# Block-diagonal convolution weights laid by DMA, for a two-layer cross convolution on 8 cores

### What does this kernel compute?

```python
def layer(x, w, qw1, qw2, kw1, kw2, qdd, kdd):      # G = 1, I = 2, M = 16
    ret = einsum('BGMTS,GMN->BGNTS', x, w + eye(16))
    ret += einsum('BGITS,BTGIM->BGMTS', einsum('BGMTS,BTGIM->BGITS', x, qw1), qw2)   # by row
    ret += einsum('BGITS,BSGIM->BGMTS', einsum('BGMTS,BSGIM->BGITS', x, kw1), kw2)   # by column
    ret += x * qdd (by row) + x * kdd (by column)
    return ret
out = layer(layer(x, L0...), L1...)
```

### What was edited?

Blocks are made as before from the factors, but each 16x16 block lands on the diagonal by a DMA from SBUF to SBUF, eight DMAs for a batch (one for each group of 16 partitions), in weight slots that are zeroed once at the start. No engine makes masked copies. W's innermost dimension is now the row or column within half a batch (16 of them), so the 128 weights that a partition gives to one matmul lie 64 bytes apart; a DMA's runs are 1 KB. The rows' blocks of both layers are made in one pass by VectorE at the start, one batch on each group of 16 partitions; the columns' blocks are made by GpSimd. The loads of X are issued by ScalarE, all at the start. After the warm-up matmuls of before (14 instead of 15), TensorE runs 92 more on small parts of the array, before the first real one.

```diff
-        W = sb("W", [P, WEIGHT_SLOTS, BATCH, GROUPS, CH])
+        W = sb("W", [P, WEIGHT_SLOTS, HALVES, GROUPS, CH, HALF])
+        RR = sb("RR", [P, HALVES, RANK, CH, HALF])
+        RL = sb("RL", [P, FACTORS, BATCH])
+        RD = sb("RD", [P, CH, HALF])
+        CR = sb("CR", [P, BATCHES, HALVES, RANK, CH, HALF])
+        CL = sb("CL", [P, LAYERS, FACTORS, COLS])
+        CD = sb("CD", [P, CH, COLS])
...
+                def load_right_of_columns(layer, nth):
+                    if layer:
+                        slot, uses = (BATCHES + nth) % WEIGHT_SLOTS, (BATCHES + nth) // WEIGHT_SLOTS + 1
+                        sp.wait_ge(spread_done[slot], SPREAD * uses)
+                    sp.dma_start(CR[:, nth].rearrange("q h i n t -> q (h i n t)"),
+                                 col_right[layer, nth].unsqueeze(1).broadcast_to([GROUPS, CH, VALUES])
+                                 ).then_inc(col_right_loaded[nth], DMA)
...
+                def wait_free(batch):
+                    if batch == 0:
+                        sp.wait_ge(zeroed_dve, 2)
+                    elif batch == 1:
+                        sp.wait_ge(zeroed_pool, 1)
+                    elif batch == 2:
+                        sp.wait_ge(zeroed_dve, 3)
+                    else:
+                        sp.wait_ge(full, BANKS_BATCH * (batch - WEIGHT_SLOTS + 1))
+                def spread(batch, first, end, signal):
                     step, nth = divmod(batch, BATCHES)
...
+                    for g in range(GROUPS):
+                        here = slice(CH * g, CH * (g + 1))
+                        if STEPS[step] in ("rows0", "rows1"):
+                            at = BATCHES * (step // LAYERS) + nth
+                            made = RR[CH * at:CH * (at + 1), first:end, 0]
+                        else:
+                            made = CR[here, nth, first:end, 0]
+                        sp.dma_start(W[here, batch % WEIGHT_SLOTS, first:end, g].rearrange("q h n t -> q h (n t)"),
+                                     made.rearrange("q h n t -> q h (n t)")).then_inc(signal, DMA)
+                def spread_rows(batch):
+                    wait_free(batch)
+                    spread(batch, 0, HALVES, spread_done[batch % WEIGHT_SLOTS])
+                def spread_columns(batch):
+                    sp.wait_ge(columns_made, batch - BATCHES + 1)
+                    wait_free(batch)
+                    spread(batch, 0, HALVES, spread_done[batch % WEIGHT_SLOTS])
...
+                sp.dma_start(RL[:, :, :].rearrange("q i t -> q (i t)"), row_left).then_inc(row_left_loaded, DMA)
+                for h in range(HALVES):
+                    sp.dma_start(RR[:, h].rearrange("q i n t -> q (i n t)"),
+                                 row_right[h].unsqueeze(1).broadcast_to([LAYERS * BATCHES, CH, VALUES // HALVES])
+                                 ).then_inc(row_right_loaded[h], DMA)
+                sp.wait_ge(rows_made, 1)
+                sp.wait_ge(zeroed_dve, 1)
+                spread(0, 0, 1, first_spread)
+                sp.wait_ge(rows_made, 2)
+                sp.wait_ge(zeroed_dve, 2)
+                spread(0, 1, HALVES, spread_done[0])
+                load_left_of_columns(0)
                 sp.dma_start(WI[:, :, :].rearrange("q l n -> q (l n)"),
                              w.unsqueeze(0).broadcast_to([GROUPS, CH, LAYERS * CH])).then_inc(w_loaded, DMA)
+                spread_rows(1)
+                load_right_of_columns(0, 0)
+                spread_rows(2)
+                load_right_of_columns(0, 1)
+                load_right_of_columns(0, 2)
+                spread_rows(3)
+                load_right_of_columns(0, 3)
+                load_left_of_columns(1)
+                for batch in range(BATCHES, 2 * BATCHES):
+                    spread_columns(batch)
+                    load_right_of_columns(1, batch - BATCHES)
+                for batch in range(2 * BATCHES, 3 * BATCHES):
+                    spread_columns(batch)
+                for batch in range(3 * BATCHES, ALL_BATCHES):
+                    spread_rows(batch)
...
+                nc.gpsimd.memset(W[:, 1].rearrange("q h g n t -> q (h g n t)"), 0.0).then_inc(zeroed_pool, 1)
+                pool.wait_ge(delta_ready, 1)
+                for layer in range(LAYERS):
+                    pool.wait_ge(col_left_loaded[layer], DMA)
+                    pool.wait_ge(w_loaded, DMA)
+                    if layer:
+                        pool.wait_ge(columns_made, BATCHES)
+                    else:
+                        chained(nc.gpsimd.tensor_tensor(WI[:, :, :], WI[:, :, :],
+                                                        delta[:, :].unsqueeze(1).broadcast_to([P, LAYERS, CH]),
+                                                        ALU.add))
+                    for n in range(CH):
+                        steps[0] += 1
+                        nc.gpsimd.tensor_scalar(CD[:, n], CL[:, layer, RANK], delta[:, n:n + 1],
+                                                WI[:, layer, n:n + 1], ALU.mult, ALU.add).then_inc(pool_step, 1)
+                    pool.wait_ge(pool_step, steps[0])
+                    for nth in range(BATCHES):
+                        pool.wait_ge(col_right_loaded[nth], DMA * (layer + 1))
+                        for h in range(HALVES):
+                            at = BATCH * nth + HALF * h
+                            left = CL[:, layer, 0:RANK, at:at + HALF].unsqueeze(2).broadcast_to([P, RANK, CH, HALF])
+                            chained(nc.gpsimd.tensor_tensor(CR[:, nth, h], CR[:, nth, h], left, ALU.mult))
+                        chained(nc.gpsimd.tensor_tensor(CR[:, nth, :, 0], CR[:, nth, :, 0], CR[:, nth, :, 1], ALU.add))
+                        base = CD[:, :, BATCH * nth:BATCH * (nth + 1)].rearrange("q n (h t) -> q h n t", h=HALVES)
+                        nc.gpsimd.tensor_tensor(CR[:, nth, :, 0], CR[:, nth, :, 0], base, ALU.add
+                                                ).then_inc(columns_made, 1)
...
             def _(act):
+                for j in range(CHUNKS):
+                    act.dma_start(X[:, CHUNK2 * j:CHUNK2 * (j + 1)].rearrange("q a s c -> q (a s c)"), x[j]
+                                  ).then_inc(x_loaded[j], DMA)
...
-                    for p in range(GROUPS - share, GROUPS):
-                        nc.scalar.activation(W[:, batch % WEIGHT_SLOTS, first:first + count, p, :],
-                                             R[:, batch % RIGHT_SLOTS, 0, first:first + count], ACT.Copy,
-                                             scale=mask[:, p:p + 1]).then_inc(act_spread, 1)
...
+                def make_rows(h):
+                    shape = [P, CH, HALF]
+                    left = RL[:, :, HALF * h:HALF * (h + 1)]
+                    nc.vector.tensor_tensor(RD[:, :, :], left[:, RANK].unsqueeze(1).broadcast_to(shape),
+                                            delta[:, :].unsqueeze(2).broadcast_to(shape), ALU.mult
+                                            ).then_inc(dve_step, 1)
+                    steps[0] += 1
+                    dve.wait_ge(row_right_loaded[h], DMA)
+                    chained(nc.vector.tensor_tensor(RR[:, h], RR[:, h],
+                                                    left[:, 0:RANK].unsqueeze(2).broadcast_to([P, RANK, CH, HALF]),
+                                                    ALU.mult))
+                    chained(nc.vector.tensor_tensor(RR[:, h, 0], RR[:, h, 0], RR[:, h, 1], ALU.add))
+                    nc.vector.tensor_tensor(RR[:, h, 0], RR[:, h, 0], RD[:, :, :], ALU.add).then_inc(rows_made, 1)
+                zero(W[:, 0, 0].rearrange("q g n t -> q (g n t)"))
+                nc.vector.tensor_reduce(delta[:, :], ident[:, :].rearrange("q (p c) -> q c p", c=CH),
+                                        mybir.AxisListType.X, ALU.add).then_inc(delta_ready, 1)
+                dve.wait_ge(delta_ready, 1)
+                dve.wait_ge(row_left_loaded, DMA)
+                make_rows(0)
+                zero(W[:, 0, 1].rearrange("q g n t -> q (g n t)"))
+                dve.wait_ge(rows_made, 1)
+                make_rows(1)
+                zero(W[:, 2].rearrange("q h g n t -> q (h g n t)"))
...
-                        last = nc.tensor.matmul(dst, W[:, batch % WEIGHT_SLOTS, within + v].rearrange("q p n -> q (p n)"),
-                                                src, start=True, stop=True)
+                        h, t = divmod(within + v, HALF)
+                        weights = W[:, batch % WEIGHT_SLOTS, h, :, :, t].rearrange("q g n -> q (g n)")
+                        last = nc.tensor.matmul(dst, weights, src, start=True, stop=True)
...
-WARM_UP = 15
+WARM_UP = 14
...
                 for _ in range(WARM_UP):
                     nc.tensor.matmul(PS[BANKS - 1][:, 0:P], ident[:, :], ident[:, :], start=True, stop=True)
+                for _ in range(12):
```

(156 more changed lines are left out.)

46 lines of the change are left out of this document (3 added, 43 removed).

### Where does the old version spend its time?

How to read it: one execution, slowest core, us unless ns; L and a number is a source line. 1 busy time by engine, 2 the same in 40 slices (tenths; PEclk the granted TensorE clock), 3 DMA queues, 4 the chain that set the end, 5 groups by cost and what they waited for, 6 DMA issues and landing times.

```text
span 156.0 us, 2682 instructions; the slowest of 8 cores (152.2 to 156.0 us)
## 1 busy us (share of the span) xinstructions
PE 130.8 (84%) x1054; PEld 129.4 (83%) x1054; DVE 130.8 (84%) x174; ACT 77.0 (49%) x126; POOL 84.6 (54%) x74
## 2 busy tenths in 40 slices
PE   6904996949931998945999999999999999999991
PEld 6904985939921997945999999999999999999991
DVE  2089999999999999999988778999998077777773
ACT  0049449742730358848029482667677795900000
POOL 8145994971998999999999999920000000000000
PEclk9995799995997599997799999999999999999999
DMA  2789999997555541402900000000000036777786
GB/s 60 135 308 307 312 321 335 345 251 233 202 168 206 210 170 51 129 2 88 315 0 4 0 0 0 4 0 0 0 4 0 0 137 273 296 299 294 305 328 230
DMA packets 8148, 24.66 MB, mean 158 GB/s; under 512 B 1072, under 2 KB 2096, under 8 KB 8136
## 3 DMA queue, kind: packets, MB, share of 16 engines
q1 hardware_dynamic: 8136, 24.50, 45.7%
HBM read 16.11 MB, written 8.39 MB: 157 GB/s over the span
## 4 chain that ended last, share of the span: by engine, by line
PE 52%; DVE 37%; DMA 4%; issue 4%; SPq 0%; DVEq 0%
PE PS L408 52%; DVE W L342 27%; DMA R<-in_row_right_dram 4%; DVE R L166 3%; DVE R L169 2%; DVE R L168 2%; DVE R L329 1%; DVE diag_dve L160 1%; SPq L197 0%; DVE X L374 0%; DVE Y L374 0%; DVE WI L363 0%; DVEq L140 0%
## 5 line engine op out<-in xcount | busy, mean ns | idle before, releaser
L408 PE MATMUL PS<-X,W 128*128 128x128 f32 x512 | 66.7, 294 | 20.5 <-issue 8.3
L408 PEld LDWEIGHTS PS<-X,W 128*128 128x128 f32 x512 | 65.5, 208 | 21.7 <-issue 16.4
L342 DVE TENSOR_SCALAR W<-R,mask 128x512 f32<-128x512 f32 (+1 forms) x75 | 59.3, 864 | 0.2
L408 PE MATMUL PS<-Y,W 128*128 128x128 f32 x512 | 57.8, 273 | 0.0
L408 PEld LDWEIGHTS PS<-Y,W 128*128 128x128 f32 x512 | 57.7, 188 | 0.0
L296 ACT ACTIVATE W<-R,mask 128x512 f32<-128x512 f32 (+1 forms) x61 | 36.2, 675 | 16.4 <-PE PS L408 11.4
L166 POOL TENSOR_TENSOR R<-L,R 128x512 f32<-128x512 f32 (+1 forms) x24 | 27.6, 1170 | 11.9 <-DMA R<-in_row_right_dram 5.0
L374 DVE TENSOR_TENSOR X<-PS,X 128x512 f32<-128x512 f32 x32 | 22.1, 692 | 11.3 <-PE PS L408 11.1
L290 ACT ACTIVATE Y<-PS 128x512 f32<-128x512 f32 x32 | 20.0, 637 | 21.3 <-PE PS L408 21.3
L290 ACT ACTIVATE X<-PS 128x512 f32<-128x512 f32 x32 | 19.7, 617 | 11.6 <-PE PS L408 11.6
L374 DVE TENSOR_TENSOR Y<-PS,Y 128x512 f32<-128x512 f32 x32 | 21.4, 699 | 3.5 <-PE PS L408 3.4
(11 more groups left out here) (13 smaller groups left out, 9.8 us busy)
## 6 DMA issues: line engine op xcount, KB each, us to landing
X<-in_x_dram SPq DMA_DIRECT2D x16, 512.0 KB, 16.8
out_dram<-X SPq DMA_DIRECT2D x13, 512.0 KB, 2.9
R<-in_col_right_dram SPq DMA_DIRECT2D x7, 512.0 KB
R<-in_row_right_dram SPq DMA_DIRECT2D x5, 512.0 KB
out_dram<-X SPq DMA_DIRECT2D x6, 256.0 KB, 2.4
R<-in_row_right_dram SPq DMA_DIRECT2D x2, 256.0 KB, 6.6
L<-in_col_left_dram SPq DMA_DIRECT2D x2, 192.0 KB, 15.1
L<-in_row_left_dram SPq DMA_DIRECT2D x1, 192.0 KB
```

What stands on the lines that cost most here:

```text
L342: nc.vector.tensor_scalar(W[:, batch % WEIGHT_SLOTS, first:first + count, p, :], R[:, batch % RIGHT_SLOTS, 0, first:first + count], mask[: ...
L408: last = nc.tensor.matmul(dst, W[:, batch % WEIGHT_SLOTS, within + v].rearrange("q p n -> q (p n)"), src, start=True, stop=True)
```

### How long did it take before?

| | before |
|---|---|
| time, median of 3 runs | 156.54 us |
| profiled execution, slowest core (0) | 156.0 us span |
| spans of the 8 cores | 152.2 to 156.0 us |
| PE / VectorE / ScalarE / GpSimd busy | 130.8 / 130.8 / 77.0 / 84.6 us |
| bytes moved | 24.66 MB, mean 158 GB/s |
| matmul instructions | 1,054 (30 of them warm-up) |

### What was predicted before the run?

TensorE's matmuls were taken as the bound, with the start exposed: 17 us start + 3 stall + 118 matmuls + 0.7 last add + about 2 store = 141, less 2 for quieter memory: 139 us, range 130 to 200.

### What happened to the run time?

New time over old: 1.652, so slower.

The changed kernel took 259.14 us (median of 4 runs, 258.81 to 259.84) beside 156.87 us for the kernel before in the same comparison: a ratio of 1.652, interval 1.643 to 1.661. It is about 102 us slower. Some executions of a kernel last 1 to 2% longer without any change to it; the ratios and intervals given here are taken without them.

A forecast was written before the change was run, and what follows sets the result against it.

The forecast's parts named there:

- All 1,024 instructions need about 118 us at 115 ns.: TensorE's matmul instructions over the whole kernel: at the second half's 115 ns each, all 1,024 take about 118 us.
- Without masked copies, the 22 us lost in the first half come back but for 3.: First half, instructions on X: 81 us where 59 would do, about 22 us idle; a 3 us stall stays.
- The strided read as the rival: TensorE's weight loads 64 bytes apart no longer hide, pace 188 ns, kernel about 215 us; chance over a third.
- Matmuls start near 17 us.: Kernel start: factors landed at 10 us, then 1.5 of making, 3.7 of issue and 2 of landing.
- A stall of 3 us at batch 1.: After the first batch: TensorE likely waits 3 us, as batch 1's DMAs queue behind those of batch 0.
- GpSimd and the DMAs keep ahead.: Per batch: GpSimd's column blocks about 5.0 us and eight DMA issues 3.7 us, both under 7.4 us of matmuls.
- The longer warm-up: Before the first real matmul: a smaller rival, holding it back by a few us; no separate chance given.

### Why was the prediction wrong?

The prediction was 139 us, faster, with a range of 130 to 200; the kernel took 259 us, where the kernel before took 157. The main cause is the weight read of the new layout. With the 128 weights of a matmul 64 bytes apart, TensorE needs 218 ns per instruction instead of 113, 108 us over 1,024 instructions. Reading contiguous weights in the changed kernel brought it to 169.9 us; the strided read alone, put into the kernel before, took it from 158.8 to 242.4.

- **"All 1,024 instructions need about 118 us at 115 ns."** This is the step that failed. It took the pace of contiguous loads into the sum for a kernel that has none. The weight loads went from 188 to 311 ns and the pace from 113 to 218 ns, so the term was 224 us in place of 118.
- **Without masked copies, the 22 us lost in the first half come back but for 3.** The prediction read them as idle time, mostly behind VectorE's masked copies. The kernel before lost 23.2 us between its first and last matmul, of which 14.5 were idle and 8.7 were matmuls at a lower clock. The changed kernel lost 1.5, but that is no proof of the step: with the strided read alone and the masked copies left in, nothing was lost either, as TensorE had become so slow that VectorE kept ahead, and its strided pace was the same at half the clock. With contiguous reads and no masked copies, 12.9 us were lost, and 18.5 when X was also held back. So in the contiguous kernels this loss shrank by some 5 to 10 us, and not by 20.
- **The strided read as the rival**, with over a third and a price of 215 us by letting loads pace TensorE at their old 188 ns. The mechanism, loads that no longer hide, was the right one and had too little weight; its price was too low, since the load itself gets longer, and with it the pace. The Trainium skill's page "SBUF — State Buffer" (section "Door 1: The DMA port swizzle") wants at least two hits in a 16-byte line for full bandwidth. The runs come close to that for weights: 119 ns per instruction at two weights to 16 bytes, against 113 contiguous, and 234 and 218 ns at one. The same passage puts the stride that is free at four f32 values; a stride of four values, 16 bytes, was measured as the most expensive, 234 ns, so the measurement decides.
- **"Matmuls start near 17 us."** They started at 29.7. Two terms were mis-sized: the landing of the first factors, 10 us in the sum and 16.3 measured, and the half batch's eight issues with their landing, 5.7 us in the sum and 11.8 measured (5.7 to issue, 6.0 to land). X on the second queue had 83.7% of the DMA engines' time between 4 and 16 us and the factors' queue 14.3%. With contiguous reads, holding X back until the factors had landed moved the first matmul from 29.9 to 18.6 us.
- **"A stall of 3 us at batch 1."** 1.3 us in the changed kernel. With contiguous reads, 2.7 us at batch 1 and 8.2 us of stalls in all.
- **GpSimd and the DMAs keep ahead.** So they did, GpSimd needing 5.1 us a batch against 14 us of matmuls. With the contiguous read, a batch of matmuls taking 7.2 us, TensorE waited for a column batch once, for 0.8 us; its other stalls were at the rows' batches and one bank. With X held back as well it waited for two, 3.2 us.
- **The longer warm-up** cost nothing: it ended at 13.5 us, 16 us ahead of the first weights.

Nor would the idea have won with the read mended as it stands. With the strided read replaced by a contiguous one and all else kept, the time was 169.9 us against 158.8 for the kernel before; with X held back as well, 163.5 against 157.0. These two multiply other values than the reference wants. And with the weights really laid out contiguously, 16x16 blocks are written in 64-byte runs, which took 197.8 us against 157.0.

What stays open: why 16 bytes apart is dearer than 64 (234 against 218 ns); how much of the 9.7 us tail of the kernel with the contiguous read comes back if the stores leave the queue of the blocks' DMAs; and a layout with two neighbouring columns side by side, which would keep the 1 KB runs. Neither of the last two was tried; the 163.5 us above, with wholly contiguous reads, suggest that such a layout alone would not win.

### What carries over to other kernels?

Before a layout is turned to please the DMAs, look at how every reader walks it: here runs of 1 KB instead of 64 bytes spared the DMAs, and the price was nearly twice the time per matmul on the engine that bounded the kernel. In f32, keep at least two of a matmul's weights within each 16 bytes: 8 bytes apart cost 5% here, 16 and 64 bytes apart about 100%. Before a gap is put down to one engine, split it into idle time and time at a lower clock: only 14.5 of the 23.2 us were idle here. And a large load moved to a second queue competes with the small one that the first instruction needs: issue it after the small one has landed, then look at what it collides with next.

### What did the runs show of the hardware that was not expected?

- TensorE's f32 pace, 128x128 weights on 128 columns, per instruction, by the distance of the weights: 4 bytes 113 ns, 8 bytes 119, 16 bytes 234, 64 bytes 218. Between 105 and 130 us the granted clock was 1.00 in each of the four changed kernels that this compares, so the clock is no part of it.
- The strided pace does not follow the granted clock, the contiguous one does. At 64 bytes it was 218 ns at 1.00 and 216 ns at 0.50 (19 instructions in 4.1 us, in the kernel before with the strided read); contiguous it was 113 ns at 1.00 and 217 ns at 0.50 (23 in 5.0 us).
- A load of weights 64 bytes apart takes 311 ns where a contiguous one takes 188, and the matmul beside it 378 instead of 273, though what it streams was laid out as before.
- Two DMA queues of unequal packets do not share evenly: 2.99 MB in 822 packets of the one against 0.45 MB in 256 of the other in the same 12 us.
- Issuing a DMA of 512 runs of 64 bytes took SyncE 0.63 us in the median but up to 4.9 us; one of 32 runs of 1 KB took 0.59 us and 1.1 at most in the changed kernel, and up to 2.9 in the kernel with X held back.
